# Two results of the last factor moved ahead, four others made in pieces of 256 columns

### What is the reference?

```python
x = x + attention(group_norm(x))        # 8 heads of 64, 1024 pixels, 512 channels
weight = einsum('pqhw,op,qi->oihw', core_tensor, last_factor, first_factor)   # rank 128, 3x3 core
x = x + conv(group_norm(x), weight, padding=1) + bias
```

### Which lines change?

In the second half, result 2 comes right after results 0 and 1, and result 3 after the low products 1 and 2. Results 4 to 7 are each made in two pieces of 256 columns, even rows and odd rows, each in a PSUM bank of its own; `zh`, `zl` and `z_full` of the second half are laid out with all even rows first. The even pieces use the four banks of results 0 to 3 once those are read. The work of VectorE and GpSimd is split anew, and all eight stores are issued by SyncE, each once both pieces of its result are added.

```diff
     CONV_ORDER = [(("high", 1), ("high", 2), ("high", 0), ("high", 3), ("low", 1), ("low", 2), ("low", 0), ("low", 3)),
-                  (("high", 1), ("high", 2), ("high", 0), ("last", 0), ("last", 1), ("low", 1), ("low", 2),
-                   ("low", 0), ("high", 3), ("low", 3))]
+                  (("high", 1), ("high", 2), ("high", 0), ("last", 0), ("last", 1), ("last", 2), ("low", 1), ("low", 2),
+                   ("last", 3), ("low", 0), ("high", 3), ("low", 3))]
     FULL_BY_DVE, FULL_BY_POOL = [(0, 2), (0, 1), (1, 1), (1, 2)], [(0, 0), (0, 3), (1, 0), (1, 3)]
     HIGH_BY_ACT = [(0, 2), (0, 0), (0, 3), (1, 0), (1, 3), (1, 1), (1, 2)]
     LOW_BY_DVE = [(0, 1), (0, 2), (0, 0), (0, 3), (1, 1), (1, 2), (1, 0), (1, 3)]
     PRODUCTS_END = [1, 2, 0, 3]
-    ADDED_BY_POOL = (1, 2, 5)
-    STORED_BY_SYNC = (0, 1, 3, 2, 4, 6, 7)
-    ADDED_BY_DVE = [n for n in range(RESULTS) if n not in ADDED_BY_POOL]
+    WHOLE, EVEN, ODD = None, 0, 1
+    RESULT_PIECES = [(n, WHOLE) for n in range(CT)] + [(4, EVEN), (5, EVEN), (6, EVEN), (4, ODD), (5, ODD), (7, EVEN),
+                                                       (6, ODD), (7, ODD)]
+    ADDED_BY_POOL = [(1, WHOLE), (3, WHOLE), (5, EVEN), (7, EVEN)]
+    ADDED_BY_DVE = [(0, WHOLE), (2, WHOLE), (4, EVEN), (6, EVEN), (4, ODD), (5, ODD), (6, ODD), (7, ODD)]
+    STORED_BY_SYNC = (0, 2, 1, 3, 4, 5, 6, 7)
+    EVEN_BANK_FREE = {4: (1, 0), 5: (1, 1), 6: (2, 1), 7: (2, 2)}
...
-        last_bank = [*st_bank, ring[:, 0, :], ring[:, 1, :], ob[:, 0, :], ob[:, 1, :]]
+        last_bank = st_bank
+        piece_bank = {(4, EVEN): st_bank[0], (5, EVEN): st_bank[1], (6, EVEN): st_bank[2], (7, EVEN): st_bank[3],
+                      (4, ODD): ring[:, 0, :], (5, ODD): ring[:, 1, :], (6, ODD): ob[:, 0, :], (7, ODD): ob[:, 1, :]}
...
-        def result(n):
+        def result(n, part):
 
             j, c = n // CT, n % CT
-            return j, c, x1[:, c, half(j)], last_bank[n]
+            tile = x1[:, c, half(j)]
+            if part is WHOLE:
+                return c, tile, last_bank[n]
+            return c, as_rows(tile)[:, part::2, :], piece_bank[n, part][:, 0:BLK]
+
+        def by_part(t, part):
+            return t if part is WHOLE else as_rows(t)
...
             for n in STORED_BY_SYNC:
 
-                if n in ADDED_BY_POOL:
-                    sp.wait_ge(last_pool, ADDED_BY_POOL.index(n) + 1)
-                else:
-                    sp.wait_ge(last_done, ADDED_BY_DVE.index(n) + 1)
+                for part in (WHOLE, EVEN, ODD):
+                    if (n, part) in ADDED_BY_POOL:
+                        sp.wait_ge(last_pool, ADDED_BY_POOL.index((n, part)) + 1)
+                    if (n, part) in ADDED_BY_DVE:
+                        sp.wait_ge(last_done, ADDED_BY_DVE.index((n, part)) + 1)
                 store(sp, n)
...
-            for i, n in enumerate(ADDED_BY_POOL):
-                _, _, tile, _ = result(n)
+            for i, (n, part) in enumerate(ADDED_BY_POOL):
+                _, tile, _ = result(n, part)
                 pool.wait_ge(last_copied, i + 1)
-                pool.tensor_tensor(tile, last_kept[i], tile, ALU.add).then_inc(last_pool, 1)
+                pool.tensor_tensor(tile, by_part(last_kept[i], part), tile, ALU.add).then_inc(last_pool, 1)
...
             act.wait_ge(bias_loaded, 16)
             keep_result(0)
             keep_product_1(1)
+            keep_result(1)
             z_high(1, 0)
             z_high(1, 1)
-            keep_result(1)
             keep_result(2)
-            act.wait_ge(last_pool, len(ADDED_BY_POOL))
-            store(act, ADDED_BY_POOL[-1])
+            keep_result(3)
...
-            def last_factor(n):
-
-                j, c, _, bank = result(n)
+            def last_factor(n, part):
+
+                c, _, bank = result(n, part)
+                j = n // CT
+                if part is EVEN:
+                    pe.wait_ge(last_done, EVEN_BANK_FREE[n][0])
+                    if n > 4:
+                        pe.wait_ge(last_copied, EVEN_BANK_FREE[n][1])
+                cols = half(j) if part is WHOLE else slice(j * HALF + part * BLK, j * HALF + (part + 1) * BLK)
                 w = slice(c * P, (c + 1) * P)
                 if c == 0:
                     pe.wait_ge(last_lo, 1)
-                    pe.wait_ge(z_hi, 2 * j + 2)
-                pe.matmul(bank, w3h[:, w], zh[:, half(j)], start=True, stop=False)
-                pe.matmul(bank, w3l[:, w], zh[:, half(j)], start=False, stop=False)
+                    pe.wait_ge(z_hi, 2 if part is WHOLE else 3 + part)
+                pe.matmul(bank, w3h[:, w], zh[:, cols], start=True, stop=False)
+                pe.matmul(bank, w3l[:, w], zh[:, cols], start=False, stop=False)
                 if c == 0:
-                    pe.wait_ge(z_lo, (1, 3)[j])
-                pe.matmul(bank, w3h[:, w], zl[:, half(j)], start=False, stop=True).then_inc(last_made, 1)
+                    pe.wait_ge(z_lo, 1 if part is WHOLE else 2 + part)
+                pe.matmul(bank, w3h[:, w], zl[:, cols], start=False, stop=True).then_inc(last_made, 1)
...
-            for n in range(2, RESULTS):
-                last_factor(n)
+                        last_factor(*RESULT_PIECES[i])
+            for n, part in RESULT_PIECES[CT:]:
+                last_factor(n, part)
...
+            def z_low(odd):
+                dve.wait_ge(z_hi, 3 + odd)
+                lo(of_parity(zl[:, half(1)], 1, odd), of_parity(z_full[1], 1, odd), of_parity(zh[:, half(1)], 1, odd), z_lo)
+
+            add_result(*ADDED_BY_DVE[0])
+            add_result(*ADDED_BY_DVE[1])
             products_join(1)
             z_rows(1, 0)
+            z_low(0)
             z_rows(1, 1)
-            for odd in range(2):
-                dve.wait_ge(z_hi, 3 + odd)
-                lo(of_parity(zl_rows, 1, odd), as_rows(z_full[1])[:, odd::2, :], of_parity(zh_rows, 1, odd), z_lo)
-
-            for n in ADDED_BY_DVE[1:]:
-                add_result(n)
+            add_result(*ADDED_BY_DVE[2])
+            z_low(1)
+            for n, part in ADDED_BY_DVE[3:]:
+                add_result(n, part)
```

More of the change, by code:

```diff
@@ L132, in build_program @@
         last_kept = [*(core_raw[:, n * QT:(n + 1) * QT, :].rearrange("p a b -> p (a b)") for n in range(2)),
-                     wo_raw[:, 1, :]]
+                     *(wo_raw[:, 1, n * BLK:(n + 1) * BLK] for n in range(2))]
         rect_wide = [core_raw[:, i * QT // 2:(i + 1) * QT // 2, :].rearrange("p a b -> p (a b)").rearrange(
@@ L147, in build_program @@
         zh, zl = oth[:, 0, :], otl[:, 0, :]
-        zh_rows, zl_rows = (z.rearrange("p (r w) -> p r w", w=WID) for z in (zh, zl))
         bounce = nc.dram_tensor("bounce", [2, HALF], F32, kind="Internal").ap()
@@ L364, in of_parity @@
         def of_parity(t, j, odd):
-            return t[:, ROWS * j + odd:ROWS * (j + 1):2, :]
+            if j == 0:
+                return as_rows(t)[:, odd::2, :]
+            return as_rows(t[:, odd * BLK:(odd + 1) * BLK])
         block = ctx.enter_context(nc.Block())
@@ L796, in z_high @@
                 act.wait_ge(z_made, 2 * j + odd + 1)
-                hi(of_parity(zh_rows, j, odd), as_rows(z_full[j])[:, odd::2, :], z_hi)
+                hi(of_parity(zh[:, half(j)], j, odd), of_parity(z_full[j], j, odd), z_hi)
             def keep_result(i):
[L800 to L803, removed]
+                n, part = ADDED_BY_POOL[i]
+                c, _, bank = result(n, part)
+                act.wait_ge(last_made, RESULT_PIECES.index((n, part)) + 1)
+                if part is not WHOLE:
                     act.wait_ge(t_lo, len(LOW_BY_DVE))
@@ L1277, in _ @@
                     else:
-                        last_factor(i)
-            for n in range(2, RESULTS):
-                last_factor(n)
+                        last_factor(*RESULT_PIECES[i])
+            for n, part in RESULT_PIECES[CT:]:
+                last_factor(n, part)
         @block.vector
@@ L1562, in z_rows, with add_result @@
                 dve.wait_ge(products_made, POINTS * j + PRODUCTS_END.index(i) + 1)
-                dve.scalar_tensor_tensor(as_rows(z_full[j])[:, odd::2, :], as_rows((product_difference if odd else product_sum)[j]),
+                dve.scalar_tensor_tensor(of_parity(z_full[j], j, odd), as_rows((product_difference if odd else product_sum)[j]),
                                          0.5, product(j, i), ALU.mult, ALU.subtract if odd else ALU.add
                                          ).then_inc(z_made, 1)
[L1567 to L1570, removed]
+            def add_result(n, part):
+                c, tile, bank = result(n, part)
+                dve.wait_ge(last_made, RESULT_PIECES.index((n, part)) + 1)
+                dve.scalar_tensor_tensor(tile, by_part(bank, part), bias_col[:, c:c + 1], tile, ALU.add, ALU.add
+                                         ).then_inc(last_done, 1)
             dve.wait_ge(y_kept, 1)
@@ L1591, in _ @@
             dve.wait_ge(bias_loaded, 16)
```

(13 more changed lines are left out.)

### Where does the old version spend its time?

One profiled execution on the slowest core, in us unless ns is written; L12 is line 12 of the kernel. 1 busy time (PEld: TensorE's weight loads), 2 busy tenths in 40 slices (PEclk: granted clock), 3 DMA queues, 4 the chain that ended last, 5 costly groups with the idle time before them and its releaser, 6 DMA issues.

```text
span 275.9 us, 3699 instructions; the slowest of 8 cores (274.9 to 275.9 us)
## 1 busy us (share of the span) xinstructions
PE 268.0 (97%) x1191; PEld 220.4 (80%) x1191; DVE 209.2 (76%) x351; ACT 176.0 (64%) x225; POOL 172.8 (63%) x152
## 2 busy tenths in 40 slices
PE   7999999999999999999999999999999999999993
PEld 6777778888788888888888888888888887777881
DVE  3778797978859758986898589587667795878883
ACT  2559677886767757785867577574456598423640
POOL 4774377899967965763776476656364289714423
PEclk9999999999999999999999999999999999999998
DMA  6770400062114205030511232050100000000026
GB/s 180 214 263 2 114 1 1 4 134 27 31 31 105 56 2 128 9 58 0 135 11 51 54 80 23 1 134 1 21 1 0 19 3 19 0 0 0 5 76 228
DMA packets 14723, 15.34 MB, mean 56 GB/s; under 512 B 8048, under 2 KB 8304, under 8 KB 14704
## 3 DMA queue, kind: packets, MB, share of 16 engines
q1 hardware_dynamic: 14560, 14.85, 22.1%
q10 hardware_dynamic: 144, 0.26, 0.3%
HBM read 7.41 MB, written 2.13 MB: 35 GB/s over the span
## 4 chain that ended last, share of the span: by engine, by line
PE 92%; DVE 4%; issue 1%; DMA 1%; ACT 0%; POOL 0%; DVEq 0%
PE st L938 10%; PE st L931 10%; PE ob L953 10%; PE ob L957 10%; PE ob L954 10%; PE ring L920 10%; PE ring L295 4%; PE ring L296 4%; PE ring L297 4%; PE st L999 3%; DVE nmax L1357 1%; DVE pl L1285 1%; PE st L295 1%; DMA qb<-nmax 1%; PE st L296 1%
## 5 line engine op out<-in xcount | busy, mean ns | idle before, releaser
L589 POOL TENSOR_TENSOR pl<-pf,ph 128x512 fp32r<-128x512 f32 x64 | 85.9, 1345 | 57.9 <-ACT ph L757 55.4
L1357 DVE TENSOR_REDUCE nmax<-ring 128x1 f32<-128x512 f32 x120 | 80.1, 683 | 21.0 <-PE ring L920 20.2
L757 ACT ACTIVATE ph<-st 128x1024 fp32r<-128x1024 f32 x64 | 65.7, 1026 | 32.7 <-PE ob L957 32.7
L754 ACT ACTIVATE pf<-st 128x1024 f32<-128x1024 f32 x64 | 65.8, 1028 | 19.7 <-PE st L938 12.2
L1285 DVE TENSOR_TENSOR pl<-pf,ph 128x512 fp32r<-128x512 f32 x64 | 64.4, 1007 | 1.6 <-ACT ph L757 0.9
L938 PE MATMUL st<-qb,kb 65*128 65x512 f32 x128 | 51.0, 398 | 0.1
L931 PE MATMUL st<-qa,ka 128*128 128x512 f32 x128 | 51.1, 399 | 0.0
L957 PE MATMUL ob<-pl,v 128*128 128x512 f32 x128 | 50.5, 395 | 0.2 <-DVE pl L1285 0.2
L953 PE MATMUL ob<-ph,v 128*128 128x512 f32 x128 | 50.6, 395 | 0.0
L954 PE MATMUL ob<-ph,v 128*128 128x512 f32 x128 | 50.2, 392 | 0.0
L920 PE MATMUL ring<-ka,qa 128*128 128x512 f32 x120 | 47.9, 402 | 0.2 <-DVE nmax L1357 0.2
(11 more groups left out here) (265 smaller groups left out, 386.0 us busy)
## 6 DMA issues: line engine op xcount, KB each, us to landing
qa<-qs SPq DMA_DIRECT2D x28, 128.0 KB, 2.9
qb<-qs SPq DMA_DIRECT2D x14, 128.0 KB, 2.5
rbc<-bounce SPq DMA_DIRECT2D x14, 128.0 KB, 3.2
out<-x SPq DMA_DIRECT2D x7, 256.0 KB, 2.8
x<-x SPq DMA_DIRECT2D x3, 512.0 KB, 7.1
wo_raw<-out_w SPq DMA_DIRECT2D x4, 256.0 KB, 4.6
wo_raw<-query_w SPq DMA_DIRECT2D x1, 768.0 KB, 4.5
core_raw<-core_w SPq DMA_DIRECT2D x1, 576.0 KB, 6.0
```

The lines of the kernel that those rows point to most:

```text
L589: pool.tensor_tensor(pl[:, g % 2, cols], pf[:, g % 2, cols], ph[:, g % 2, cols].bitcast(F32), ALU.subtract).then_inc(low_pool, 1)
L754: act.activation(pf[:, g % 2, :], scores, ACT.Exp).then_inc(exp_full, 1)
L757: act.activation(ph[:, g % 2, :], scores, ACT.Exp).then_inc(exp_hi, 1)
L1357: dve.tensor_reduce(nmax2[:, t, j:j + 1], ring_bank(item), AX.X, ALU.max, negate=True).then_inc(max_read, 1)
```

### How fast was the old version?

| what | value |
|---|---|
| median of three runs | 278.34 us |
| the profiled execution's own time | 277.61 us |
| its span, slowest core | 275.9 us (cores 274.9 to 275.9) |
| TensorE busy, share of the span | 97% |
| VectorE, ScalarE, GpSimd busy | 76%, 64%, 63% |
| granted TensorE clock, lowest core mean | 0.995 |
| addition of one result, 128x512, VectorE | 0.75 us |
| addition of one result, 128x512, GpSimd | 1.30 us |

### What was predicted before the run?

The prediction took TensorE to bound the kernel nearly everywhere, but VectorE's last two additions and then the stores to bound its last ten microseconds. A 0.3 us saving, less a little for rate dips, gave 278.34 - 0.25 = 278.1 us, range 277.5 to 278.8.

### Did it help?

About level: a run takes 0.33% more time than it did.

The changed kernel takes 278.81 us, the median of ten runs, against 278.10 us for ten runs of the kernel before: a ratio of 1.0033 with a 95% interval of 1.0024 to 1.0042. It is slower by about 0.9 us (by the ratio; the medians differ by 0.7 us). The spans of the cores say the same: their mean over all ten runs is 276.35 us. The spans of the ten runs beside it are not on record, but two other groups of 19 runs of the kernel before gave 275.61 and 275.88 us.

A forecast was written before the change was run, and what follows sets the result against it.

The forecast's parts named there:

- The convolutions end 1.4 us later, and TensorE's products themselves cost nearly the same: Second half's end: results 2 and 3 ahead put convolutions' end near 268.3 us; 24 products at 0.12 us end near 271.2.
- Two waits of 0.1 to 0.2 us for the low parts, TensorE done 0.4 us later than before, the last addition 0.3 us later: Second half's preparation, no longer hidden: two stalls of 0.1 to 0.2 us, TensorE ending near 271.4 us, last addition 272.1.
- The stores queue in the tail, and four instead of six will shorten it: Kernel's tail: four stores issued from about 270.6 to 272.1 us, bytes ending near 274.1 against 274.4 us, 0.3 us saved.
- strongest way to slower: Second half's preparation: a low part half a microsecond later slides odd pieces and four stores, 278.9 us; slower overall 0.17.

### Why was the prediction wrong?

The prediction was 278.1 us, a gain of 0.25 us with a range up to 278.8 us; measured was 278.81 us and a ratio of 1.0033, so a loss of 0.9 us by the ratio (0.7 us between the medians).

**Main cause.** The train of stores that ends the kernel starts too late, because the additions that it waits for come about a microsecond later. Times here are means of the eight cores, counted from the start of TensorE's first product of result 0. The store of result 4, the first of the last four, was issued at 8.46 us, where I had counted on 7.5 us; the four went out back to back and their last bytes came at 12.21 us, against 11.70 us for the six before. Of the results behind it, the stores of 6 and 7 were also 1.2 to 1.4 us later than before, that of 5 only 0.2 us. The last addition, by which the delay is measured below, ended at 9.85 us instead of 8.77 us. Results 2 and 3, moved ahead, took away the TensorE work behind which the second half's rows and low parts were prepared. Two shares of the 1.08 us were measured. 0.55 us is VectorE held up by GpSimd: the low part of the even rows, a VectorE subtraction of the rows `z` and their high part, takes 0.97 us instead of 0.42 us on all eight cores, because GpSimd adds result 3 at that moment. With that addition cut to 8 columns the last addition ended at 9.30 us, the ratio fell from 1.0033 to 1.0015, each against its own runs of the kernel before, and the mean span by 0.42 us (276.35 to 275.93 us, from two groups of runs). The other 0.53 us is the preparation itself, exposed, and the pieces; with results 2 and 3 moved ahead and no pieces, and no GpSimd addition beside a low part, the last addition came 1.36 us later and the ratio was 1.0046.

**The convolutions end 1.4 us later, and TensorE's products themselves cost nearly the same: right.** The last convolution product started 4.95 us after the start of result 0 instead of 3.54 us. 24 products of 256 columns at 0.12 us are 2.88 us, against 2.76 us for the 12 of 512 columns that they replace.

**Two waits of 0.1 to 0.2 us for the low parts, TensorE done 0.4 us later than before, the last addition 0.3 us later: this is the step that failed.** I counted each low part at about half of the 0.99 us that the two took before, without asking what GpSimd would be doing at its new time. In the kernel before, GpSimd added its second result from 5.47 us on, when both low parts were over (5.27 us); the new order put the addition of result 3 at 4.56 to 5.84 us and the even low part at 5.15 us. TensorE then waited 0.45 us for the even low part alone, ended 1.3 us later than before, and the last addition came 1.08 us later. That this is the addition's doing, and a wait rather than a slower rate, was shown by moving it: made to start behind the even low part, it left that at 0.42 us and stretched the odd one to 0.84 us, and in both kernels the stretched one ended 0.28 us after the GpSimd addition. The trace of the kernel before held the price already: in an earlier stage low parts of the same form, beside GpSimd instructions, took 0.69 to 0.96 us on all eight cores, and each ended 0.28 us after the GpSimd instruction. The Trainium skill states this rule on the page "SBUF — State Buffer", in the section "Who interferes with whom": a VectorE instruction with both inputs in SBUF and a GpSimd instruction that reads SBUF exclude each other, and the later one blocks until the first is done. The trace agrees: the low part reads `z` and its high part from SBUF; a VectorE addition with one input in PSUM, inside the same GpSimd addition, kept its 0.48 us.

Even without that wait the term was too small. With GpSimd's addition cut down, TensorE still ended at 8.74 us, 0.76 us later than before, not 0.4 us. About 0.17 us passes before the first even piece, waiting for its high part; the first even and first odd pieces take 0.59 and 0.58 us instead of 0.36 us; and 0.12 us is the difference of the products. That makes 0.74 us. Half additions at the end (0.88 us for two, against 1.43 us for two whole ones) give 0.2 us of it back: the last addition ended 0.56 us after TensorE, where it ended 0.79 us after it before.

**The stores queue in the tail, and four instead of six will shorten it: right in kind.** The kernel before with the stores of results 2 and 3 left out had a tail (the time from the start of result 0 to the end of the span) of 12.03 us instead of 12.79 us, and spans 0.39 us shorter. In the changed kernel the time behind the last addition fell from 4.0 us to 3.3 us (3.8 us in a second execution). I expected the four stores to be issued from 7.5 us on (270.6 us less 263.1 us) and their bytes to end at 11.0 us (274.1 us less 263.1 us). The first was issued at 8.46 us, because both pieces of result 4 have to be added and the second stands behind the odd low part on VectorE; the first bytes came 0.81 us after that, not 0.7 us, the four stores took 0.73 us each, not 0.70 us, and the bytes ended at 12.21 us. A gain of 0.4 to 0.8 us met a delay of 1.1 us. One reading was off as well: the prediction has the bytes of the kernel before end at 274.4 us, but that core's last packets ran until 274.8 us. Read rightly, the forecast gain would have been larger, and further from what came.

**The prediction's strongest way to slower named the right mechanism, and its number is partly luck.** It said that a low part half a microsecond later than counted slides every odd piece and all four stores, for 278.9 us. That happened, with 0.55 us; the prediction gave it no cause and held it for the less likely case. But the number came near only because there was more: without that wait, with GpSimd's addition cut down, the kernel still took 278.57 us and the last addition was still 0.53 us late.

**What stays open.** The change costs 0.76 us in the mean span against the kernel before in the same group of runs. In its first ten runs it was 0.74 us against a group taken apart from them (two such groups of the kernel before differ by 0.27 us). In two single executions the tail grew by 0.33 and 0.90 us. The rest of the 0.74 us lies in when result 0 starts, a difference that is there in the first 75 us, in kernels with the old order too. Between the two tails it is how fast the last stores landed: issued within 0.02 us of the same time, the last one landed at 12.73 us in the one execution and at 13.29 us in the other. Why was not found. The pieces alone, with the old order, had a last addition only 0.20 us later and spans 0.45 us longer, but a ratio of 1.0044; what adds to the time outside the spans there, as in some runs of every kernel with pieces, wasn't found. How the 0.53 us divides between exposed preparation and pieces is argued from TensorE's starts, not isolated.

### What carries over to other kernels?

When work is moved ahead of a chain that it used to hide, list for the new time of every link what the other engines do then: a GpSimd addition that was harmless behind VectorE's SBUF-only work becomes a full wait beside it. Compare the durations of one form along the whole trace of before: a blocked instruction is shown as busy, not as waiting, and here 0.42 us against 0.96 us for the same form gave the price away. Before a queue of stores is shortened by making results earlier, ask which store starts the last train; a result in two pieces that is stored whole leaves only with its later piece. Measure the gain by itself first: leaving out two stores showed that there was 0.4 to 0.8 us to win, against 1.36 us that the reorder alone puts on the last addition.

### What did the runs show of the hardware?

VectorE's 128x256 subtraction with both inputs in SBUF took 0.42 us alone and 0.84 to 0.97 us when it came while a 1.29 us GpSimd addition was under way, ending 0.28 us after it on all eight cores. In the kernel before, beside GpSimd instructions of 128x256, it took 0.69 to 0.96 us and ended 0.28 us after them. The 0.28 us is less than the 0.42 us that it takes alone, so the wait doesn't add its full length. In the run with the addition moved, the hold-up seems to have gone the other way too: GpSimd's next half addition, started at 270.18 us while VectorE's subtraction was not over (270.50 us), took 0.92 us instead of 0.74 us; no run isolates this. A TensorE product of 256 columns that had waited was followed by the next one after 0.22 us instead of 0.12 us (270.09 to 270.31 us in the changed kernel), so each wait cost about 0.1 us more than its bracket shows.
